# Graph network on one core: one-hots in one operation, sums and maxima added in one pass

**Trace summary.** The page is one execution under the profiler, slowest core; times in us unless marked ns, Lnnn a source line. Parts: engine busy times, 40 slices in busy tenths (PEclk is TensorE's granted clock), DMA queues, the critical chain, the costliest instruction groups (busy, mean ns, idle before and its releaser), DMA issues. The chain is left out here.

```text
span 2364.9 us, 43959 instructions
## 1 busy us (share of the span) xinstructions
PE 1545.5 (65%) x8119; PEld 1147.3 (49%) x8119; DVE 1708.9 (72%) x6985; ACT 592.3 (25%) x1718; POOL 1701.0 (72%) x1794
## 2 busy tenths in 40 slices
PE   5566666666666666665776676666666666666675
PEld 4333433343343443343446666655566655566542
DVE  8777777777777777777657776777777777777767
ACT  5222222222222222222462212212221222212213
POOL 6777777777777777776457777777777777777733
PEclk8778888888888888887778888898888899988986
DMA  5333333333333333333034444444444444444421
GB/s 177 91 91 90 92 91 91 92 89 92 91 90 92 92 89 92 91 90 78 28 100 120 118 119 117 119 118 119 118 117 119 118 119 117 117 120 118 116 73 60
DMA packets 214454, 240.60 MB, mean 102 GB/s; under 512 B 97210, under 2 KB 165562, under 8 KB 214426
## 3 DMA queue, kind: packets, MB, share of 16 engines
q0 software_dynamic: 79872, 164.11, 28.0%
q1 hardware_dynamic: 134182, 76.07, 11.8%
q10 hardware_dynamic: 372, 0.12, 0.0%
HBM read 226.85 MB, written 13.26 MB: 102 GB/s over the span
## 5 line engine op out<-in xcount | busy, mean ns | idle before, releaser
L495 POOL DMA_INDIRECT rows<-table,indices x832 | 801.6, 964 | 258.6 <-issue 255.8
L543 POOL DMA_INDIRECT rows<-table,indices x832 | 793.2, 953 | 267.4 <-issue 243.3
L762 PE MATMUL ps<-onehot,msg 128*97 128x128 f32 x1664 | 290.4, 329 | 392.4 <-DVE sum_feat L1018 389.4
L762 PEld LDWEIGHTS ps<-onehot,msg 128*97 128x97 f32 x1664 | 234.4, 197 | 551.4 <-DVE sum_feat L1018 529.8
L668 ACT ACTIVATE ends<-ps,is_end 128x96 f32<-128x96 f32 x832 | 215.6, 342 | 829.8 <-PE ps L846 826.4
L752 PE MATMUL ps<-w_edge,stream 128*128 128x384 f32 x832 | 412.7, 633 | 0.0
L1106 DVE TENSOR_TENSOR_SCAN scanned<-stream,ps 96x512 f32<-96x512 f32 x208 | 252.8, 1215 | 198.3 <-PE ps L838 195.7
L990 DVE TENSOR_TENSOR pre<-rows,ps 128x768 f32<-128x768 f32 x208 | 198.5, 954 | 234.1 <-DMA rows<-table,indices 231.5
L838 PE MATMUL ps<-ident,rows 128*96 128x128 f32 x832 | 147.6, 305 | 278.5 <-DMA rows<-table,indices 277.7
L1085 DVE TENSOR_SCALAR onehot<-columns,dst_rel 128x128 f32<-128x128 f32 x832 | 248.8, 299 | 97.5 <-PE ps L854 91.9
L1009 DVE TENSOR_SCALAR onehot<-columns,dst_rel,gate 128x128 f32<-128x128 f32 x832 | 285.9, 344 | 31.7 <-DVE gate L999 16.3
(11 more groups left out here) (112 smaller groups left out, 1211.1 us busy)
## 6 DMA issues: line engine op xcount, KB each, us to landing
stream<-same_dst SPq DMA_DIRECT2D x208, 192.0 KB
rows<-table,indices POOLq DMA_INDIRECT x1664
stream<-in_edge_attr_t SPq DMA_DIRECT2D x208, 64.0 KB, 2.1
indices<-in_src_lanes SPq DMA_DIRECT2D x416, 2.0 KB, 1.7
table<-rows SPq DMA_DIRECT2D x13, 386.0 KB, 3.4
table<-pre SPq DMA_DIRECT2D x13, 384.0 KB, 2.5
stream<-inv_degree SPq DMA_DIRECT2D x13, 192.0 KB, 2.8
out<-x_nodes SPq DMA_DIRECT2D x13, 192.0 KB, 1.9
```

The source lines that it names most:

```text
L495: nc.gpsimd.indirect_dma_start(rows[:, slot, j * ROW0:(j + 1) * ROW0], None, table0[:, :], bass.IndirectOffsetOnAxis(ap=indices[:, slot, j ...
L543: nc.gpsimd.indirect_dma_start(rows[:, slot, j * ROW1:(j + 1) * ROW1], None, table1[:, :], bass.IndirectOffsetOnAxis(ap=indices[:, slot, j ...
L762: last = nc.tensor.matmul(ps[0:D + 1, 4 + slot % 2, j * P:(j + 1) * P], msg[:, slot % 2, j, :], onehot[:, slot % 2, j, :], start=True, sto ...
```

**Old kernel.**

| what | value |
|---|---|
| three timed runs: median, lowest, highest | 2358.14, 2358.06, 2359.24 us |
| profiled execution, a fourth one, known by its span alone | 2364.9 us |
| busy in the span: TensorE, VectorE, ScalarE, GpSimd | 1545.5, 1708.9, 592.3, 1701.0 us |
| 1400 to 2200 us, in the second edge stage: VectorE, GpSimd busy | 579.45, 606.12 us |
| 300 to 1000 us, in the first edge stage: VectorE, GpSimd busy | 512.27, 531.77 us |
| mean granted TensorE clock | 0.845 |

**Computes.**

```
h = relu(layernorm(x));  e = concat(h[src], edge_attr)
messages = gelu(e @ mW1 + mb1) @ mW2 + mb2
gates = sigmoid(gelu(e @ gW1 + gb1) @ gW2 + gb2)
aggregated = segment_sum(messages * gates, dst)
u = h + (gelu(concat(h, aggregated) @ uW1 + ub1) @ uW2 + ub2)
x = x + layernorm(u) * ln_g + ln_b

h = relu(layernorm(x));  deg = segment_sum(1, dst)
mean = segment_sum(h[src], dst) / max(deg, 1)
hp = relu(h @ W_pool + b_pool)
h_max = where(deg > 0, segment_max(hp[src], dst), 0)
out1 = batch_norm(h @ W_self1 + mean @ W_neigh1)
out2 = batch_norm(h @ W_self2 + h_max @ W_neigh2)
x = x + leaky_relu(out1 + out2)
```

**Modification.**

- First edge stage: the one-hots of a group are made by one VectorE operation over 4 x 128 columns, without the gate. The gate goes into the last column of `msg`, and ScalarE multiplies each message tile by it in four operations.
- Second edge stage: the one-hots are made in the same way. The scan begins with the last column of the scan before, so that the maximum runs on from tile to tile and group to group; only the true last edge of a destination is kept (`is_end` no longer marks each tile's last lane), so each destination has one maximum, and adding it to zero replaces taking the maximum.
- `sum_feat` and `max_feat` are two halves of one tile, `both_feat`. The row sums move from step 0 to step 2, just ahead of the picking products, in neighbouring PSUM banks, and one VectorE operation per tile adds both.
- GpSimd's gather in the second stage now waits for the picking product of the buffer's earlier group, where it waited for its row sums.

```diff
-        sum_feat = sb("sum_feat", [D + 1, NPAD])
-        max_feat = sb("max_feat", [D, NPAD])
+        both_feat = sb("both_feat", [D + 1, 2, NPAD])
+        sum_feat = both_feat[:, 0, :]
+        max_feat = both_feat[0:D, 1, :]
...
-            sp.wait_ge(sums_added, ET)
+            sp.wait_ge(windows_added, ET)
             sp.dma_start(degree[:, :], sum_feat[D:D + 1, :].rearrange("a (p t) -> a p t", p=P)).then_inc(degree_moved, 16)
...
             def gather1(step):
                 at, slot, turn = step.item()
                 wait(pool, index1_loaded[slot], (turn + 1) * 16)
-                wait(pool, rows_summed, at - RING + 1)
+                wait(pool, picked, at - RING + 1)
...
+                if (c := step.item(1)):
+                    at, slot, turn = c
+                    wait(act, gate_done, at + 1)
+                    wait(act, msg_gelu, at + 1)
+                    for j in range(GROUP):
+                        last = nc.scalar.activation(msg[:, slot % 2, j, 0:D], msg[:, slot % 2, j, 0:D], ACT.Copy,
+                                                    scale=msg[:, slot % 2, j, D:D + 1])
+                    last.then_inc(msg_scaled, 1)
...
-                    wait(pe, msg_gelu, at + 1)
+                    wait(pe, msg_scaled, at + 1)
                     wait(pe, onehot_done, at + 1)
...
             def edges1(step):
                 if (c := step.item(2)):
                     at, slot, turn = c
+                    wait(pe, onehot1_done, at + 1)
+                    wait(pe, windows_added, GROUP * (at - 1))
+                    for j in range(GROUP):
+                        nc.tensor.matmul(ps[0:D + 1, 4 + 2 * (slot % 2), j * P:(j + 1) * P],
+                                         rows[:, slot, j * ROW1:j * ROW1 + D + 1],
+                                         onehot[:, slot, j, :], start=True, stop=True)
                     wait(pe, ends_done, at + 1)
-                    wait(pe, maxima_added, GROUP * (at - 1))
+                    if isinstance(at, int) and at == 0:
+                        pe.wait_ge(ends_padded, 1)
                     for j in range(GROUP):
-                        last = nc.tensor.matmul(ps[0:D, 6 + slot % 2, j * P:(j + 1) * P], ends[:, slot % 2, j, :],
+                        last = nc.tensor.matmul(ps[0:D + 1, 5 + 2 * (slot % 2), j * P:(j + 1) * P], ends[:, slot % 2, j, :],
                                                 onehot[:, slot, j, :], start=True, stop=True)
                     last.then_inc(picked, 1)
...
-                if (c := step.item(0)):
-                    at, slot, turn = c
-                    wait(pe, onehot1_done, at + 1)
-                    wait(pe, sums_added, GROUP * (at - 1))
-                    for j in range(GROUP):
-                        last = nc.tensor.matmul(ps[0:D + 1, 4 + slot % 2, j * P:(j + 1) * P],
-                                                rows[:, slot, j * ROW1:j * ROW1 + D + 1],
-                                                onehot[:, slot, j, :], start=True, stop=True)
-                    last.then_inc(rows_summed, 1)
...
-            dve.wait_ge(dst_float, 3)
-            nc.vector.tensor_scalar(is_end[:, :], is_end[:, :], lane[:, 0:1], None, ALU.max).then_inc(dst_ready, 1)
+            dve.wait_ge(dst_float, 2)
...
+            def mark_columns(half, at, done):
+                nc.vector.tensor_tensor(onehot[:, half, :, :], columns[:, :].unsqueeze(1).to_broadcast([P, GROUP, P]),
+                                        dst_rel[:, bass.ds(at * GROUP, GROUP)].unsqueeze(2)
+                                        .to_broadcast([P, GROUP, P]), ALU.is_equal).then_inc(done, 1)
...
-                    nc.vector.tensor_scalar(gate[:, slot % 2, :], tanh[:, slot % 2, :], 0.5, 0.5, ALU.mult, ALU.add)\
+                    nc.vector.tensor_scalar(msg[:, slot % 2, :, D:D + 1].rearrange("p t f -> p (t f)"),
+                                            tanh[:, slot % 2, :], 0.5, 0.5, ALU.mult, ALU.add)\
                       .then_inc(gate_done, 1)
+                    mark_columns(slot % 2, at, onehot_done)
...
-                zero, one, three = step.item(0), step.item(1), step.item(3)
-                if one:
-                    sum_base = bases(one[0])
+                zero, three = step.item(0), step.item(3)
                 if three:
-                    max_base = bases(three[0])
+                    base = bases(three[0])
                 if zero:
-                    wait(dve, picked, zero[0] - RING + 1)
...
+                    at, slot, turn = zero
+                    wait(dve, picked, at - RING + 1)
+                    mark_columns(slot, at, onehot1_done)
                 if three:
...
+                    at, slot, turn = three
+                    wait(dve, picked, at + 1)
+                    for j in range(GROUP):
+                        window = both_feat[:, :, bass.ds(base[j], P)]
+                        wait(dve, windows_added, at * GROUP + j)
+                        half = slot % 2
+                        nc.vector.tensor_tensor(window, window, ps[0:D + 1, 4 + 2 * half:6 + 2 * half, j * P:(j + 1) * P],
+                                                ALU.add).then_inc(windows_added, 1)
                 if zero:
...
+                    wait(dve, scan_done, at)
+                    first = isinstance(at, int) and at == 0
                     nc.vector.tensor_tensor_scan(scanned[:, slot % 2, :], stream[0:D, slot, :], ps[0:D, slot % 2, :],
-                                                 0.0, ALU.mult, ALU.max).then_inc(scan_done, 1)
+                                                 0.0 if first else scanned[:, (slot + 1) % 2, CHUNK - 1:CHUNK],
+                                                 ALU.mult, ALU.max).then_inc(scan_done, 1)
```

More of the change, by code:

```diff
@@ L130, in gnn @@
         tanh = sb("tanh", [P, 2, GROUP])
-        gate = sb("gate", [P, 2, GROUP])
         onehot = sb("onehot", [P, RING, GROUP, P])
         scanned = sb("scanned", [D, 2, GROUP * P])
-        ends = sb("ends", [P, 2, GROUP, D])
+        ends = sb("ends", [P, 2, GROUP, D + 1])
         h_tile = sb("h_tile", [P, 2, 4, D])
@@ L162, in gnn @@
         columns = sb("columns", [P, P])
-        lane = sb("lane", [P, 1])
         ones = sb("ones", [P, P])
@@ L242, in gnn @@
         gate_done = sem("gate_done")
+        msg_scaled = sem("msg_scaled")
         onehot_done = sem("onehot_done")
@@ L283, in gnn @@
         picked = sem("picked")
-        rows_summed = sem("rows_summed")
-        sums_added = sem("sums_added")
-        maxima_added = sem("maxima_added")
+        windows_added = sem("windows_added")
+        ends_padded = sem("ends_padded")
         degree_moved = sem("degree_moved")
@@ L451, in _ @@
               .then_inc(columns_made, 1)
-            nc.gpsimd.iota(lane[:, :], [[0, 1]], 0, 1, allow_small_or_imprecise_dtypes=True)\
-              .then_inc(columns_made, 1)
-            pool.wait_ge(columns_made, 2)
+            pool.wait_ge(columns_made, 1)
             def prepare(step):
@@ L667, in edges1 @@
                     for j in range(GROUP):
-                        last = nc.scalar.activation(ends[:, slot % 2, j, :], ps[:, 2 + slot % 2, j * D:(j + 1) * D],
+                        last = nc.scalar.activation(ends[:, slot % 2, j, 0:D], ps[:, 2 + slot % 2, j * D:(j + 1) * D],
                                                     ACT.Copy, scale=is_end[:, bass.ds(at * GROUP + j, 1)])
@@ L732, in _ @@
             last.then_inc(base_spread, 1)
-            pe.wait_ge(dst_ready, 3)
+            pe.wait_ge(dst_ready, 2)
             pe.wait_ge(edge_weights_loaded, 16 * N_EDGE_WEIGHTS)
@@ L848, in edges1 @@
                     last.then_inc(turned_back, 1)
-                if (c := step.item(0)):
-                    at, slot, turn = c
-                    wait(pe, onehot1_done, at + 1)
-                    wait(pe, sums_added, GROUP * (at - 1))
-                    for j in range(GROUP):
-                        last = nc.tensor.matmul(ps[0:D + 1, 4 + slot % 2, j * P:(j + 1) * P],
-                                                rows[:, slot, j * ROW1:j * ROW1 + D + 1],
-                                                onehot[:, slot, j, :], start=True, stop=True)
-                    last.then_inc(rows_summed, 1)
             walk_edges(pe, 2, edges1)
-            pe.wait_ge(sums_added, ET)
-            pe.wait_ge(maxima_added, ET)
+            pe.wait_ge(windows_added, ET)
             pe.wait_ge(update_kept, NCH)
@@ L895, in _ @@
             nc.vector.memset(u_chunk[D:D + 1, :, :], 1.0).then_inc(cleared, 1)
-            nc.vector.memset(msg[:, :, :, D:D + 1], 1.0).then_inc(sums_zero, 1)
             def moments(of, to, slot, done, ready):
@@ L947, in _ @@
             nc.vector.tensor_tensor(is_end[:, :], dst_i[:, :], next_i, ALU.not_equal).then_inc(dst_float, 1)
-            dve.wait_ge(columns_made, 2)
-            nc.vector.tensor_scalar(lane[:, :], lane[:, :], float(P - 1), None, ALU.is_ge).then_inc(dst_float, 1)
```

(23 more changed lines are left out.)

**After the run.** Run time went up by 3.4%.

The changed kernel takes 2437.6 us (median of 4 runs, 2435.53 to 2446.49) where the kernel before takes 2358.69 us (2358.06 to 2362.48): a ratio of 1.034, with a 95% interval of 1.0319 to 1.036. The profiled execution has a span of 2433.7 us. That of the kernel before, with 2364.9 us, was one of its slower executions, so the rows differ by some 10 us less than the medians do.

The account below looks back on a forecast made before the run. The prediction took both edge stages to be bound by GpSimd issuing gathers, leaving only the ends: 4.9 us later for the degree chain, 1 us gained, in sum +4 us. It gave 2362 us, range 2353 to 2367.

Parts of the forecast that it names:

- about 5.0 us whatever VectorE does: Both edge stages: GpSimd issuing gathers one after the other sets a group of four's cost at about 5.0 us.
- The way to the other side: Both edge stages: fewer VectorE operations disturb GpSimd less, gathers of 964 ns become like 953, 9 us gained, giving 2353 us.
- No stall on the picking products: Second edge stage: a row buffer, free only after the picking products, is ready 4 us before GpSimd wants it again.
- The sums that are ready later: End of the second stage: last sums are added only with the last maxima, so the degree chain starts 4.9 us later.
- One microsecond gained at the end of the first stage: End of the first edge stage: one-hots no longer alternate with additions, an estimated 1 us gained.
- VectorE's and ScalarE's load: Less VectorE work, and four ScalarE scalings in the first stage: both wait for gathers there, so steady state isn't shortened.

**Why the prediction was wrong.**

The prediction was 2362 us, within 2353 to 2367, with the change about neutral. It became 2437.6 us, 3.4% slower.

**The main cause.** One VectorE operation compares 4 x 128 column numbers with destinations, both read from SBUF, and runs for 0.68 us. A gather that GpSimd starts while it runs is held until it has ended, and ends 0.82 us after it, where an undisturbed gather takes 0.95 us from its start. GpSimd issues one gather after another in both edge stages, 0.30 us apart, and sets the length of the stages, so each such wait is added to the time: the gathers' busy time grew by 23.9 us in the first edge stage and 45.0 us in the second, and the idle time between them did not change. With the one-hots made by four operations of 128 columns against a scalar column, and all else of the change kept, the kernel took 2359.25 us, 1.0006 times the kernel before (0.9992 to 1.0019). With the operation kept at its 0.68 us and only the column numbers read from PSUM in the first edge stage, the gathers of that stage went from 825.5 us to 790.1 and the time from 2437.6 to 2403.19 us. And with the one operation put alone into the second stage of the kernel before, that kernel took 2382.41 us for 2361.59.

Of the second stage's loss in the changed kernel, 24 us fell on 46 gathers that began during a scan (the running maximum on VectorE), which the one-hot operation follows: 22 of them ended 0.82 us after that operation and 18 after the scan. Scans that begin with a constant gained nothing (2443.1 us), and in the kernel before none of 207 gathers was held by a scan with its first value from SBUF, so the scan was not seen to cost anything by itself. Why 18 gathers were let in at the scan's end stays open.

The Trainium skill's page "SBUF — State Buffer", section "Who interferes with whom", states that a VectorE instruction with two SBUF inputs contends with a GpSimd instruction that reads SBUF, because the second input comes through a read interface that both share. Its section "SBUF: two separate sides" adds that whichever starts first has the shared ports for its whole instruction, and that the other fully blocks. Where VectorE is first, the traces agree: in the first edge stage, 73 gathers that started 0.03 to 0.50 us into the operation with both inputs in SBUF took 1417 ns on average, and of 61 that started so into the same operation with one input in PSUM the longest took 947 ns. Where a gather of that stage began at most 0.03 us before or after the operation, VectorE was the one that waited, but not for the gather's whole instruction: the operation took up to 0.75 us instead of 0.68, and ended 0.22 us before the gather did. There the measurement decides.

**The step that failed.** The prediction had both edge stages bound by GpSimd's gathers, and a group of four costing "about 5.0 us whatever VectorE does". The first half is right and decides the result; the second half is the error, as it put the price of a gather that meets a VectorE operation at nothing. The sum of the rows is 5.1 us a group, and the changed kernel had 5.2 in the first stage and 5.3 in the second. The profile of the kernel before already had a sign against it: gathers took 964 ns on average in one stage and 953 in the other, where the median of both was 949, so some were being held by something. In its trace most of the slower ones had met the one-hot operations, and those lost up to 0.16 us each in the second stage.

**The way to the other side had the wrong sign.** The prediction named interference of VectorE with GpSimd, but took it that fewer operations mean less of it, for a gain of 9 us. What counted was not the number but the length of one operation with two tensors from SBUF. Four operations of 0.34 us against scalar columns cost the gathers of the first stage 11 to 12 us before, and one of 0.68 us cost them 34. Fewer gathers began during it (107, where 175 had begun in one of the four), but each held one waited longer: 73 took 1417 ns on average, where those 175 took 1012. Cut into four of its own kind, two tensors each, it left 12.5 us of the loss of 79 (2374.05 against 2361.59 us). The gain that the prediction named did exist: with the column numbers in PSUM the gathers of the first stage took 790.1 us, 11.5 less than in the profile before the change, and 8.6 less than in the kernel before with only the scan's first value changed (798.7).

**No stall on the picking products: right.** The new wait of the second stage's gathers was to have 4 us to spare. In the changed kernel the first gather into a buffer began 4.6 us (median; 1.6 at the least) after the end of the picking product that it had to wait for. The profile names that product as the end of a pause of GpSimd 44 times, but none is longer than 0.3 us, the usual pause between two gathers.

**The sums that are ready later: right in kind, too large.** The degree transfer was to start 4.9 us later behind the last rows; it started 9.34 us behind the last transposes where it had been 4.30, so 5.0 later. But the first mean came only 3.4 us later (17.37 for 13.99). Before, VectorE took up the degrees only when it had finished the last maxima, 4.3 us after the transfer was issued; now it is free and takes them 2.8 us after. So 1.5 us of the delay is given back there. From the last gather's end to the end of the program it takes 95.8 us, where it took 93.8; what made the part behind the first mean shorter was not followed.

**One microsecond gained at the end of the first stage: not seen.** From the start of the last gather of the first stage to that of the first of the second it took 113.6 us before and takes 113.4 now.

**VectorE's and ScalarE's load: right.** 97 us less of VectorE's work left the pauses between the gathers as they were (258.3 us for 258.6 in the first stage, 266.8 for 267.4 in the second). 220 us more of ScalarE's cost nothing that can be measured: the kernel with the one-hots in four compares with a scalar column has the same scalings and is at 1.0006 of the time before.

**What to carry to other kernels.**

Where GpSimd issues the gathers and sets the pace, look at what VectorE runs at the same time, and at the longest of its operations with two tensors from SBUF, before its busy share: merging four short ones into a long one can cost more than all its saved overhead. Reading one input from PSUM, where 128 columns were free in the first edge stage, took the interference away at the same length of operation. In a profile, compare mean, median and maximum of the bottleneck's instructions: an unchanged median with a higher mean says that some of them are being held, and the timeline around the longest says by whom.

**What the runs showed of the hardware.**

- In the changed kernel 185 held gathers ended 0.82 us after the one-hot operation that held them, to within 0.01 us, whether they had waited 0.02 or 1 us; undisturbed gathers take 0.946 us. An estimate from these two figures: a gather needs what VectorE holds some 0.13 us after its start (0.946 - 0.82), and does the rest in its usual time.
- In the first edge stage a gather that began less than about 0.03 us after the operation wasn't held: the one at 707.73 us, 0.02 us after its one-hots, took 0.95 us, and the one at 317.56, 0.04 us after, took 1.46. Where the gather wasn't held, VectorE waited: the operation at 707.71 took 0.74 us, that at 317.52 took 0.68. So a few hundredths of a microsecond in the phase between the two engines decide whether a gather is held.
- A gather can be held by an operation that hasn't begun: with scans that begin with a constant, one that started within a scan ended 0.83 us behind the one-hots that followed the scan. With the scan alone, in the kernel before with its first value from SBUF, none of 207 was held.
- Four short operations in a row, with two tensors from SBUF each, can hold a gather through all four (1.57 us), and mostly let it in between when they compare with a scalar column. What makes this difference stays open.
